# Attention and mixture-of-experts block on eight cores: a rearranged prologue, two column and slot orders, and two bank copies moved to VectorE

## The chip, the cores and the metric

The kernel runs on the 8 cores of one Trainium2 chip. Each core does two of the 16 sequences by itself, with no exchange between cores. The metric is the device time of one execution in microseconds, which is that of the slowest core.

## The reference

For x of shape (16, 512, 128):

```python
x = x + layernorm(attention(layernorm(x)))
x = x + layernorm(experts(layernorm(x)))
```

- attention: 16 heads of 64. q, k, v are products of the input with Wq, Wk, Wv; q and k are divided by their root mean square over the 64 columns of a head and multiplied by learned weights. Scores are q·k/8 plus a causal bias: minus the distance of query and key, times a slope of the head, times a gate of the key. The gate is the softplus of k against a unit vector u of the head. Softmax, product with v, product with Wproj.
- experts: a router picks 4 of 16 experts per token (2 of 4 groups kept, weights normalised), all experts are computed as `silu(x @ gate) * (x @ up) @ down`, weighed and summed, and a shared expert is added.

## The kernel before

A core does its two sequences (t = 0 and 1, 512 tokens each) as one software pipeline, and every engine has its own program; only semaphores order them. The core's program is a prologue, two iterations and a tail.

- **Pieces and banks.** TensorE's work outside the scores is cut into named pieces: `xT` (input turned), `qk0`/`qk1` (a chunk of 128 tokens of k or q for the first or second group of 8 heads; chunks 0 to 3 are k, 4 to 7 are q), `v0`/`v1`, `gl` (gate logits), `tq`/`tk` (a head pair of q or k turned), `al` (bias columns turned), `pv` (probabilities times v), `ty` (outputs turned), `gate`/`up`, `wT` (routing weights turned) and `wbc` (routing weights spread over the experts' rows). The order of the pieces is written out by hand in `PROLOGUE`, `FIRST_SLOTS` and `SECOND_SLOTS`; each piece takes the next of four PSUM banks in turn, and TensorE waits until the piece four places earlier has been taken out of its bank (`free_bank`).
- **Iteration.** Each of the 8 slots m of an iteration scores a head pair in three units, with `pv` of the pair before, and the slot's other pieces between or behind the units. fp32 products are split into a high and a low part, so that one product is three matmuls (L941 to L943, and L967 for the scores; L975 adds the bias).
- **Prologue of a core.** SyncE issues the loads in one queue, ScalarE a few small ones. VectorE normalises x (L1319); TensorE turns it (L1045); ScalarE and VectorE make its high and low part. Then come the eight chunks `qk0`. For each chunk ScalarE squares the bank (L767) and copies the bank out (L757), and VectorE sums the squares (L1414). After the fourth chunk VectorE takes the mean square (L1353), ScalarE a logarithm and an exponential, VectorE corrects the root (L1365 to L1368) and scales a head pair (L1427). Then `tk` and `tq` are turned, split into parts (L715, L720 on ScalarE, L1400, L1407 on VectorE), and the first scores start (L967).
- **Weights.** The first k and q weights are split into parts by ScalarE and VectorE. The other four chunks are split by GpSimd in `split_w1` (cast L600, subtraction L602), two early, two only after the bias columns are ready. GpSimd also fills pads (L571 to L573), computes four row patterns for the bias (L579) from a row of positions that is loaded to all partitions, and masks the probabilities (L592).
- **Bias columns.** `alibi_columns` is a chain of twelve short VectorE instructions (L1468 to L1485), each behind the one before; its end lets TensorE do `al` (L1037), and ScalarE's copy of that lets the scores of the next four head pairs start. It runs once in the prologue and once in slots 3 and 7 of t = 0.
- **Small weights.** The root-mean-square weights q_rms_w and k_rms_w are put into the four quarters of `wcol` by four DMAs of 64 elements each; VectorE's `query_scale` (L1327) waits for all four.

Of the kernel before, what the change touches and what calls it, by code (L numbers as in the profile page):

```python
# [15 lines left out]
P = 128  # L16
# [28 lines left out]
    [("ty", 5), ("gate", 8), ("up", 8), ("ty", 6), ("wT", 0), ("wbc", 0), ("wbc", 1), ("wbc", 2)],  # L45
# [15 lines left out]
EARLY_SPLITS = 2  # L61
# [51 lines left out]

def nth(t, off, per, i):

    return t * per + (off * per + i + 1)


def build(nc, x, Wq, Wk, Wv, WkT, Wproj, q_rms_w, k_rms_w, omega, u, router_wT, e_bias, gate_up_T, down_T,
# [29 lines left out]
    with ExitStack() as ctx:  # L149
# [31 lines left out]
        const = sb("consts", [P, P + NT + H + 2 * NT])  # L181
# [3 lines left out]
        row_coef = const[:, P + NT + H:P + NT + H + 2 * NT]  # L185
        ident_b = sb("ident_bf16", [P, P], BF16)
# [3 lines left out]
        wcol = sb("wcol", [2 * D, 2])  # L190
# [102 lines left out]
        rows_in = sem("rows_in")  # L293
        u_in = sem("u_in")
        small_in = sem("small_in")
# [209 lines left out]
        @block.sync  # L505
        def _(sp):
            sp.dma_start(xin[:, :, :], x_v[0]).then_inc(x_loaded, 16)
            sp.dma_start(w_raw[:, w_cols("k", 0)], Wk[:, 0:BANK]).then_inc(w_loaded["k", 0], 16)
            sp.dma_start(const[:, :], consts).then_inc(consts_in, 16)
            sp.dma_start(w_raw[:, w_cols("q", 0)], Wq[:, 0:BANK]).then_inc(w_loaded["q", 0], 16)  # L510
            for dst, src in [
                (wcol[0:D, 0:1], q_rms_w.rearrange("(d a) -> d a", a=1)),
                (wcol[D:2 * D, 0:1], q_rms_w.rearrange("(d a) -> d a", a=1)),
                (wcol[0:D, 1:2], k_rms_w.rearrange("(d a) -> d a", a=1)),
                (wcol[D:2 * D, 1:2], k_rms_w.rearrange("(d a) -> d a", a=1)),
            ]:
                sp.dma_start(dst, src).then_inc(small_in, 16)
            sp.dma_start(wkT, WkT).then_inc(wkT_in, 16)
            sp.dma_start(w_raw[:, w_cols("v", 0)], Wv[:, 0:BANK]).then_inc(w_loaded["v", 0], 16)
            for k, g in W_CHUNKS[3:]:  # L520
                src = {"q": Wq, "k": Wk, "v": Wv}[k]
                sp.dma_start(w_raw[:, w_cols(k, g)], src[:, g * BANK:(g + 1) * BANK]).then_inc(w_loaded[k, g], 16)
            for dst, c in zip(gu_raw, GU_PIECES):
                sp.dma_start(dst, gate_up_T[:, c]).then_inc(gu_in, 16)
            sp.dma_start(tri_f, tri_in.rearrange("p (e k) -> p e k", k=E)).then_inc(experts_in, 16)
            sp.dma_start(sel_f, sel_in).then_inc(experts_in, 16)
            for dst, src in [
                (rt[:, :], router_wT), (dn[:, :, :], down_T), (wp[:, :, :], Wproj),
                (ebias_b[:, :], e_bias.partition_broadcast(P)),
            ]:  # L530
                sp.dma_start(dst, src).then_inc(experts_in, 16)

            sp.wait_ge(xres_ready, 1)
            sp.dma_start(xin[:, :, :], x_v[1]).then_inc(x_loaded, 16)
            sp.wait_ge(out_ready, 1)
            sp.dma_start(out_v[0], normed[:, :, :]).then_inc(out_free, 16)
            for k, part in enumerate(OUT_PARTS):
                sp.wait_ge(late_ready, k + 1)
                m = slice(part.start, part.stop)
                sp.dma_start(out_v[1][:, m, :], out_last[:, m, :]).then_inc(out_free, 16)  # L540
            sp.wait_ge(out_free, 16 * (B - 1 + len(OUT_PARTS)))
# [3 lines left out]
        def _(pool):  # L545
# [10 lines left out]
            step(pool.memset(neg_half[:, :], -0.5))  # L556

# [12 lines left out]
            for g in range(2):  # L570
                pool.memset(vg[g][:, :, 0:HG * VW].rearrange("p n (h d) -> p n h d", d=VW)[:, :, :, D:VW], 1.0)  # L571
            pool.memset(wtok[:, :, :], 0.0)
            pool.memset(al[:, :, :], 0.0).then_inc(pads_ready, 1)  # L573
# [30 lines left out]
            def prologue():  # L604

                pool.wait_ge(rows_in, 32)
                alibi_row_pattern(0)
                for n, (k, g) in enumerate(W_CHUNKS[FAST_CHUNKS:]):
                    if n == EARLY_SPLITS:
                        pool.wait_ge(alibi_ready, 1)  # L610
                        for m in range(1, PAIRS // 2):
                            alibi_row_pattern(m)
                    split_w1(n, k, g)
# [42 lines left out]
        def _(act):  # L656
            for dst, src in [(u_heads[:, :], u), (wk_b[:, :], k_rms_w.partition_broadcast(H))]:
                act.dma_start(dst, src).then_inc(u_in, 16)
            act.dma_start(omega_b[:, :], omega.partition_broadcast(P)).then_inc(rows_in, 16)
            act.dma_start(rows_f[:, :], alibi_rows_in.partition_broadcast(P)).then_inc(rows_in, 16)  # L660
# [27 lines left out]
            def omega_softplus():  # L688

                act.wait_ge(rows_in, 32)  # L690
                act.activation(soft[:, 0, :], omega_b[:, :], ACT.Abs).then_inc(omega_exp, 1)
                act.wait_ge(omega_exp, 1)
                act.activation(soft[:, 1, :], soft[:, 0, :], ACT.Exp, scale=-1.0).then_inc(omega_exp, 1)
                act.wait_ge(omega_exp, 2)
                act.activation(soft[:, 2, :], soft[:, 1, :], ACT.Ln, bias=1.0).then_inc(omega_ln, 1)
# [56 lines left out]
            def evacuate_chunk(t, kind, i):  # L752

                g, off = int(kind[2]), offset(t, kind, i)
                if i == 0 and not first_head(t, off):
                    act.wait_ge(k_turned, nth(t, off, PAIRS, PAIRS // 2 * (g + 1) - 1 - PAIRS))
                act.activation((k_tok if is_k(i) else q_tok)[:, tile_of(i), g * HG:(g + 1) * HG, 0:D],  # L757
                               bank(t, kind, i)[:, :].rearrange("p (h d) -> p h d", d=D),
                               ACT.Copy).then_inc(qk_copied, 1)
# [9 lines left out]
            def piece(t, kind, i):  # L769
# [10 lines left out]
                if kind in ("qk0", "qk1"):  # L780
                    square(t, off, kind, i)
                    evacuate_chunk(t, kind, i)
# [14 lines left out]
                if kind == "xT":  # L797
                    act.wait_ge(xT_turned, nth(t, off, 1, 0))
                    if t == -1:
# [4 lines left out]
                        omega_softplus()  # L804
# [16 lines left out]
            def prologue():  # L821

                for kind, i in PROLOGUE:
# [445 lines left out]
        def _(dve):  # L1269
# [54 lines left out]
            def query_scale():  # L1324

                dve.wait_ge(small_in, 64)
# [18 lines left out]
            def gate_weights():  # L1345

                dve.wait_ge(wg_proj, 2)
                dve.tensor_scalar(wg[:, :], U_BANK[:, P:P + H], float(D) ** -0.5, None, ALU.mult).then_inc(wg_ready, 1)

# [256 lines left out]
            def piece(t, kind, i):  # L1606
# [6 lines left out]
                if kind in ("qk0", "qk1"):  # L1613
                    square_sums(t, off, int(kind[2]), i)
                if kind == "gl" and t >= 0:
# [50 lines left out]
            def iteration(t):  # L1666

                chain = route_chain(t, -1)
                for m in range(PAIRS):
# [4 lines left out]
                    for kind, i in others(t, m):  # L1674
                        piece(t, kind, i)
                        if kind == "tk":
                            if t + after < B and not late_scale:
                                scale_pair(t, after, pair, 1)
                                scale_pair(t, after, pair, 0)
                            if t == 0 and m == 3:  # L1680
                                alibi_columns(t, 0, 1)
                            if t == 0 and m == 7:
                                alibi_columns(t, 1, 0)
                            if t == 1 and m == 6:
# [239 lines left out]
```

## Time and profile before

| | us |
|---|---|
| median of 3 runs | 254.17 |
| lowest and highest run | 251.25, 254.44 |
| the profiled execution | 252.65 |
| span of its slowest core (core 1) | 250.9 |
| spans of its other cores | 246.6 to 249.6 |

The span runs from the first to the last instruction on a core; the profiled execution lies 1.75 us above the span of its slowest core. The profile is of core 1 where no other core is named. TensorE is busy for 90% of the span, VectorE for 71%, ScalarE for 57% and GpSimd for 24%; a TensorE matmul's end is modelled, so that a busy TensorE is not one at its peak.

### The profile page before, as it was taken

Reading aid. Unit: us, or ns where it says so; the run is one execution under the profiler, and the core shown is the slowest. Engines: PE = TensorE matmul, PEld = TensorE weight load, DVE = VectorE, ACT = ScalarE, POOL = GpSimd, SP = SyncE. Lnnn points to the kernel's source line nnn. Section 1 sums busy time; section 2 is a strip of 40 time slices with the busy share of each in tenths; the row PEclk is TensorE's granted clock in tenths of the full one; section 3 lists DMA queues with packets and bytes.
Section 4 is the critical chain, followed back from the end, with each engine's and each line's share of the span. In section 5 each row is a group of like instructions: output and inputs, shape, how many; then the busy total and the mean of one; then the engine's idle time right before and its main releaser. Section 6 shows DMA issues by size and latency. Waiting matters only on the chain.

```text
span 250.9 us, 6680 instructions; the slowest of 8 cores (246.6 to 250.9 us)
## 1 busy us (share of the span) xinstructions
PE 225.7 (90%) x2675; PEld 187.2 (75%) x2675; DVE 178.6 (71%) x491; ACT 144.0 (57%) x312; POOL 60.1 (24%) x114
## 2 busy tenths in 40 slices
PE   0488799999799999889999999999999899999892
PEld 0366478878498797677898787878768788998691
DVE  2669877859658767868726895888597568577943
ACT  3288788877658888649736759745454121425120
POOL 1433492321103311303021323303032012100232
PEclk9999999999799999999999999999999999999999
DMA  5399201000000000000000000000000000000011
GB/s 139 123 269 273 87 0 44 3 0 4 0 3 3 1 4 3 0 3 3 3 0 0 4 3 3 1 3 3 3 0 3 1 3 0 3 0 0 4 42 42
DMA packets 5550, 6.76 MB, mean 27 GB/s; under 512 B 1200, under 2 KB 3632, under 8 KB 5520
## 3 DMA queue, kind: packets, MB, share of 16 engines
q1 hardware_dynamic: 5168, 6.06, 8.5%
q8 instruction: 21, 0.34, 0.6%
q10 hardware_dynamic: 352, 0.28, 0.5%
q14 instruction: 9, 0.07, 0.1%
HBM read 5.82 MB, written 0.52 MB: 25 GB/s over the span
## 4 chain that ended last, share of the span: by engine, by line
PE 65%; DVE 18%; ACT 5%; DMA 4%; issue 4%; SPq 1%; POOL 1%; POOLq 0%; DVEq 0%; ACTq 0%
PE ps_work L998 14%; PE ps_scores L967 13%; PE ps_work L948 5%; PE ps_work L941 5%; PE ps_work L943 4%; PE ps_work L942 4%; DMA wcol<-in_k_rms_w 4%; PE ps_scores L975 3%; PE ps_work L1139 3%; PE ps_work L1079 3%; PE ps_work L1006 2%; DVE ssq L1414 2%; DVE qk L1427 2%; PE ps_work L1204 2%; PE ps_scores L1148 2%
## 5 line engine op out<-in xcount | busy, mean ns | idle before, releaser
L592 POOL TENSOR_SCALAR_AFFINE_SELECT probs<-probs 128x384 f32<-128x384 f32 x64 | 32.3, 536 | 106.4 <-ACT probs L705 106.4
L705 ACT ACTIVATE probs<-ps_scores 128x384 f32<-128x384 f32 (+1 forms) x96 | 43.7, 532 | 18.2 <-PE ps_scores L975 18.1
L998 PE MATMUL ps_work<-v,probs 128*64 128x66 f32 x1280 | 41.4, 225 | 0.4 <-DVE th L1592 0.4
L998 PEld LDWEIGHTS ps_work<-v,probs 128*64 128x64 f32 x1280 | 39.2, 139 | 3.4 <-issue 2.6
L967 PE MATMUL ps_scores<-q_lo,k_hi 64*128 64x256 f32 (+2 forms) x128 | 28.9, 446 | 0.1
L1414 DVE TENSOR_REDUCE ssq<-sq 128x8 f32<-128x512 f32 x32 | 21.3, 681 | 7.4 <-ACT sq L767 6.9
L1427 DVE TENSOR_TENSOR qk<-qk,rms 128x512 f32<-128x512 f32 x32 | 24.0, 787 | 0.1
L941 PE MATMUL ps_work<-w_lo,xT_hi 128*128 128x512 f32 x48 | 21.5, 449 | 1.3 <-ACT xT_hi L800 1.0
L767 ACT ACTIVATE sq<-ps_work 128x512 f32<-128x512 f32 x32 | 19.6, 613 | 3.8 <-DVE ssq L1414 2.3
L967 PE MATMUL ps_scores<-q_hi,k_hi 64*128 64x256 f32 (+2 forms) x128 | 21.2, 325 | 0.0
L967 PE MATMUL ps_scores<-q_hi,k_lo 64*128 64x256 f32 (+2 forms) x128 | 21.0, 323 | 0.0
L975 PE MATMUL ps_scores<-alibi_queries,alibi_keys 64*128 64x512 bf16 (+3 forms) x128 | 20.5, 314 | 0.0
L757 ACT ACTIVATE qk<-ps_work 128x512 f32<-128x512 f32 x32 | 19.8, 619 | 0.0
L942 PE MATMUL ps_work<-w_hi,xT_lo 128*128 128x512 f32 x48 | 19.6, 408 | 0.0
L943 PE MATMUL ps_work<-w_hi,xT_hi 128*128 128x512 f32 x48 | 19.5, 407 | 0.0
L948 PE MATMUL ps_work<-consts,qk 128*128 128x128 f32 x128 | 17.6, 279 | 2.0 <-DVE qk L1427 2.0
L967 PEld LDWEIGHTS ps_scores<-q_lo,k_hi 64*128 64x128 f32 x128 | 12.6, 193 | 7.9 <-issue 7.0
L715 ACT ACTIVATE q_hi<-ps_work,wqk 128x512 fp32r<-128x512 f32 x16 | 11.0, 690 | 12.4 <-PE ps_work L948 12.4
L1400 DVE SCALAR_TENSOR_TENSOR q_lo<-ps_work,wqk,q_hi 128x512 fp32r<-128x512 f32 x16 | 12.0, 748 | 8.1 <-ACT q_hi L715 8.1
L948 PEld LDWEIGHTS ps_work<-consts,qk 128*128 128x128 f32 x128 | 13.8, 141 | 3.6 <-issue 2.2
L1394 DVE TENSOR_TENSOR y_pair<-ps_work,rsum 128x256 f32<-128x256 f32 x32 | 13.6, 425 | 2.1
L1389 DVE RECIPROCAL rsum<-ps_work 128x4 f32<-128x4 f32 x32 | 5.7, 178 | 13.0 <-PE ps_work L998 12.8
(212 smaller groups left out, 466.0 us busy)
## 6 DMA issues: line engine op xcount, KB each, us to landing
hT<-in_gate_up_T SPq DMA_DIRECT2D x3, 256.0 KB, 6.6
dn<-in_down_T SPq DMA_DIRECT2D x1, 576.0 KB, 7.9
xin<-in_x SPq DMA_DIRECT2D x2, 256.0 KB, 3.6
hT<-in_Wk SPq DMA_DIRECT2D x2, 256.0 KB, 7.7
hT<-in_Wq SPq DMA_DIRECT2D x2, 256.0 KB, 9.5
probs<-in_WkT SPq DMA_DIRECT2D x1, 512.0 KB, 10.9
hT<-in_Wv SPq DMA_DIRECT2D x2, 256.0 KB, 10.9
wp<-in_Wproj SPq DMA_DIRECT2D x1, 512.0 KB, 8.4
```

The source lines that it names most:

```text
L592: last = pool.affine_select(out=v, in_=v, compare_op=ALU.is_ge, fill=0.0, base=0, pattern=[[0, len(cols)], [1, P]], channel_multiplier=-1)
L705: act.activation(pr[2 * (m % 2) + b][:, c0:c0 + n], ps_s[(3 * m + k) % 2][b][:, skipped:skipped + n], ACT.Exp).then_inc(exp_ready, 1)
L757: act.activation((k_tok if is_k(i) else q_tok)[:, tile_of(i), g * HG:(g + 1) * HG, 0:D], bank(t, kind, i)[:, :].rearrange("p (h d) -> p h ...
L941: pe.matmul(dst, lhs_hi, rhs_lo, start=True, stop=False)
L942: pe.matmul(dst, lhs_lo, rhs_hi, start=False, stop=False)
L943: return pe.matmul(dst, lhs_hi, rhs_hi, start=False, stop=True)
L948: last = pe.transpose(dst[:, n * P:(n + 1) * P], tok[:, n, 2 * m:2 * m + 2, :].rearrange("p h d -> p (h d)"), ident[:, :])
L967: pe.matmul(ps_s[n_unit % 2][b][:, c:c + n], lhs[half_of(b), keys], rhs[half_of(b), queries], start=lhs is kh and rhs is ql, stop=False)
L975: last.append(pe.matmul(ps_s[n_unit % 2][b][:, c + n - WIDTH[j]:c + n], alT[m // 4][half_of(b), keys], alQ[half_of(b), m % 4, T - WIDTH[j] ...
L998: last = pe.matmul(y[rows_, i * P:i * P + VW], pr[h % 4][:, at:at + P // 2], vg[g][:, j, c:c + VW], start=(j == 0), stop=(j == i))
L1414: dve.tensor_reduce(ssq[:, 1 - is_k(i), tile_of(i), :], sq[i % 2][:, :].rearrange("p (h d) -> p h d", d=D), AX_X, ALU.add).then_inc(ssq_re ...
L1427: dve.tensor_tensor(tokens, tokens, rms[:, g, :, 1 - is_q, in_group].unsqueeze(3).to_broadcast([P, NT, 2, D]), ALU.mult).then_inc(q_scaled ...
```

## The change

- **Loads.** The four DMAs of the root-mean-square weights go; the weights come as two more columns of the constants. SyncE waits for the first k weights before it issues the v weights, which now go ahead of the turned k weights (`wkT`). The row of positions moves from ScalarE's queue to SyncE's, behind all weight chunks.
- **GpSimd.** The pads are filled before the first layer norm, no longer between it and the identity's cast. All four weight splits run one after the other, ahead of the first row pattern; the wait for the bias columns now stands behind them.
- **ScalarE.** The softplus of omega runs before the prologue's pieces and waits for omega alone.
- **VectorE.** `copied_on_vector` is true for chunks 3 and 7 of the prologue's `qk0`. Their bank is copied out by VectorE (`copy_chunk`, behind the sum of squares, and for the last k and last q chunk also behind the mean square), no longer by ScalarE. ScalarE's copy of chunk 4 then waits for VectorE's copy of chunk 3, as both count on one semaphore.
- **Orders.** In slots 3 and 7 of t = 0 `alibi_columns` runs ahead of the two scalings of a head pair, not behind them. In the last slot of t = 1, `wT` goes ahead of `("up", 8)` and `("ty", 6)`.

```diff
-    [("ty", 5), ("gate", 8), ("up", 8), ("ty", 6), ("wT", 0), ("wbc", 0), ("wbc", 1), ("wbc", 2)],
+    [("ty", 5), ("gate", 8), ("wT", 0), ("up", 8), ("ty", 6), ("wbc", 0), ("wbc", 1), ("wbc", 2)],
...
+def copied_on_vector(t, i):
+    return t == -1 and i % 4 == 3
...
 sync:
-            for dst, src in [(wcol[0:D, 0:1], q_rms_w...), (wcol[D:2 * D, 0:1], q_rms_w...),
-                             (wcol[0:D, 1:2], k_rms_w...), (wcol[D:2 * D, 1:2], k_rms_w...)]:
-                sp.dma_start(dst, src).then_inc(small_in, 16)
+            sp.wait_ge(w_loaded["k", 0], 16)
+            sp.dma_start(w_raw[:, w_cols("v", 0)], Wv[:, 0:BANK]).then_inc(w_loaded["v", 0], 16)
             sp.dma_start(wkT, WkT).then_inc(wkT_in, 16)
-            sp.dma_start(w_raw[:, w_cols("v", 0)], Wv[:, 0:BANK]).then_inc(w_loaded["v", 0], 16)
             for k, g in W_CHUNKS[3:]:
...
+            sp.dma_start(rows_f[:, :], alibi_rows_in.partition_broadcast(P)).then_inc(rows_in, 16)
 gpsimd:
             step(pool.memset(neg_half[:, :], -0.5))
+            (the memsets of vg, wtok and al, which stood behind the power of u_norm)
...
-                pool.wait_ge(rows_in, 32)
-                alibi_row_pattern(0)
-                for n, (k, g) in enumerate(W_CHUNKS[FAST_CHUNKS:]):
-                    if n == EARLY_SPLITS:
-                        pool.wait_ge(alibi_ready, 1)
-                        for m in range(1, PAIRS // 2):
-                            alibi_row_pattern(m)
-                    split_w1(n, k, g)
+                for n, (k, g) in enumerate(W_CHUNKS[FAST_CHUNKS:]):
+                    split_w1(n, k, g)
+                pool.wait_ge(rows_in, 16)
+                alibi_row_pattern(0)
+                pool.wait_ge(alibi_ready, 1)
+                for m in range(1, PAIRS // 2):
+                    alibi_row_pattern(m)
 scalar:
+                if i and copied_on_vector(t, i - 1):
+                    act.wait_ge(qk_copied, nth(t, off, N_QK, i - 1))
...
-                    evacuate_chunk(t, kind, i)
+                    if not copied_on_vector(t, i):
+                        evacuate_chunk(t, kind, i)
...
+                omega_softplus()
                 for kind, i in PROLOGUE:
 vector:
+            def copy_chunk(t, off, i):
+                dve.wait_ge(qk_copied, nth(t, off, N_QK, i - 1))
+                dve.tensor_copy((k_tok if is_k(i) else q_tok)[:, tile_of(i), 0:HG, 0:D],
+                                bank(t, "qk0", i)[:, :].rearrange("p (h d) -> p h d", d=D)).then_inc(qk_copied, 1)
...
                     square_sums(t, off, int(kind[2]), i)
+                    if copied_on_vector(t, i):
+                        copy_chunk(t, off, i)
...
                         if kind == "tk":
-                            if t + after < B and not late_scale:
-                                scale_pair(t, after, pair, 1)
-                                scale_pair(t, after, pair, 0)
                             if t == 0 and m == 3:
                                 alibi_columns(t, 0, 1)
                             if t == 0 and m == 7:
                                 alibi_columns(t, 1, 0)
+                            if t + after < B and not late_scale:
+                                scale_pair(t, after, pair, 1)
+                                scale_pair(t, after, pair, 0)
```

## Rows read from the trace of the kernel before

**Rows 1.** All cores: span from first to last instruction, mean granted clock.

```profile
core 1: 250.9 us, clock 0.992
...
core 3: 249.6 us, clock 0.990
...
core 7: 247.4 us, clock 0.998
```

**Rows 2.** Timeline, TensorE, the first scores of cores 1, 3 and 7 (start, length).

```profile
29.34 0.50 PE L967 MATMUL ps_scores<-q_lo,k_hi 64*128 64x512 f32 x2
...
28.06 0.50 PE L967 MATMUL ps_scores<-q_lo,k_hi 64*128 64x512 f32 x2
...
27.41 0.50 PE L967 MATMUL ps_scores<-q_lo,k_hi 64*128 64x512 f32 x2
```

**Rows 3.** Busy time in windows (PE to POOL), then the granted clock: cores 1, 3.

```profile
66.00:68.00 2.00, 2.00 (x14) 1.17 (x10) 0.69 (x1) 1.58 (x4) 0.00 (x0) 0.50 0.00 0
...
235.00:240.00 5.00, 5.00 (x35) 5.00 (x35) 2.09 (x7) 1.50 (x4) 2.09 (x4) 0.75 0.03 8
```

**Rows 4.** Timeline, core 1: bias columns, slots 3 and 7, masks in last slot.

```profile
60.83 1.28 DVE L1427 TENSOR_TENSOR qk<-qk,rms 128x512 f32<-128x512 f32 x2
...
61.56 1.90 POOL L592 TENSOR_SCALAR_AFFINE_SELECT probs<-probs 128x384 f32<-128x384 f32 x4 [7.96 <-ACT probs L705]
...
64.99 0.38 PE L1037 MATMUL ps_work<-ident_bf,alibi_tok 128*128 128x128 bf16 x4 [1.73 <-DVE alibi_tok L1485]
...
103.31 1.60 DVE L1427 TENSOR_TENSOR qk<-qk,rms 128x512 f32<-128x512 f32 x2
...
107.55 0.38 PE L1037 MATMUL ps_work<-ident_bf,alibi_tok 128*128 128x128 bf16 x4 [2.00 <-DVE alibi_tok L1485]
...
192.72 1.49 POOL L592 TENSOR_SCALAR_AFFINE_SELECT probs<-probs 128x384 f32<-128x384 f32 x4 [6.84 <-ACT probs L705]
```

**Rows 5.** Timeline, core 1: first and last of the prologue's twelve bias-column instructions.

```profile
26.49 0.18 DVE L1468 SCALAR_TENSOR_TENSOR gz<-gz,gsp 128x32 f32<-128x32 f32 x1
...
28.26 0.46 DVE L1485 TENSOR_TENSOR alibi_tok<-alibi_rest,alibi_tok 128x32 bf16<-128x32 f32 x2
```

**Rows 6.** Timeline, core 1: the routing weights' turn in the last slot.

```profile
193.46 0.60 ACT L750 ACTIVATE th<-ps_work 128x512 f32<-128x512 f32 x1
...
194.40 0.60 PE L1102 MATMUL ps_work<-consts,wtok 128*96 128x128 f32 x4
...
195.82 0.94 PE L1107 MATMUL ps_work<-wT,sel 96*128 96x512 f32 x3 [0.82 <-ACT wT L819]
```

**Rows 7.** Groups by form: VectorE's copy of a bank, ScalarE's copy of one.

```profile
L1638 DVE COPY v<-ps_work 128x512 f32<-128x512 f32 x5 | 3.5, 692 | 0.1
...
L757 ACT ACTIVATE qk<-ps_work 128x512 f32<-128x512 f32 x8 | 4.8, 600 | 0.0
```

**Rows 8.** Timeline, core 7: mean square and root of the k chunks.

```profile
17.99 0.59 ACT L757 ACTIVATE qk<-ps_work 128x512 f32<-128x512 f32 x1
...
18.03 0.18 DVE L1353 TENSOR_SCALAR msq<-ssq 128x32 f32<-128x32 f32 x1
...
18.99 0.19 DVE L1365 SCALAR_TENSOR_TENSOR ms_fix<-ms_inv 128x32 f32<-128x32 f32 x1
```

**Rows 9.** Timeline, core 1: the same two VectorE instructions, and GpSimd's subtraction.

```profile
17.86 1.27 POOL L602 TENSOR_TENSOR w_lo<-hT,w_hi 128x512 fp32r<-128x512 f32 x1
...
17.87 1.30 DVE L1353 TENSOR_SCALAR msq<-ssq 128x32 f32<-128x32 f32 x1
...
19.86 1.24 DVE L1365 SCALAR_TENSOR_TENSOR ms_fix<-ms_inv 128x32 f32<-128x32 f32 x1
```

**Rows 10.** Timeline, VectorE: small-weights wait (core 1), first norm (core 3), later norm (core 1).

```profile
14.31 0.16 DVE L1327 SCALAR_TENSOR_TENSOR wqk<-wcol 128x1 f32<-128x1 f32 x1 [2.10 <-DMA wcol<-in_k_rms_w]
...
7.59 1.77 DVE L1319 TENSOR_SCALAR normed<-xin,ln_mean_var,ln_rstd 128x128 f32<-128x128 f32 x4 [0.97 <-POOL ln_rstd L564]
...
64.66 1.11 DVE L1291 TENSOR_SCALAR normed<-xin,ln_mean_var,ln_rstd 128x128 f32<-128x128 f32 x4
```

## The prediction and its working

> **What bounds the kernel now.** I read the view of the cores first. Core 1 is the slowest with 250.9, core 3 has 249.6, core 7 247.4 [rows 1]. The reader is to ask where 3.5 us between cores with the same work come from. The timeline of TensorE answers: the first scores start at 29.34 on core 1, 28.06 on core 3, 27.41 on core 7 [rows 2]. From there to the end core 7 takes 247.4 - 27.41 = 219.99, core 1 221.56, core 3 221.54. So all cores take 220.0 and two of them 1.55 more. The windows show that addition: TensorE runs at half of its granted clock (1.2 instead of 2.4 GHz) at 66 to 68 on core 1, and for half of 235 to 240 on core 3 [rows 3]. On core 1 the fall comes just behind an idle time of 1.73 at L1037 [rows 4]. The model is therefore: time = start of the first scores + 219.99 + 1.55 where the clock falls once, on the worst core, + 1.75 (the profiled 252.65 less the span of 250.9). The median of the runs, 254.17, lies 1.52 above the profiled execution, about one such fall.
>
> Behind the first scores TensorE is busy nearly throughout, so there only its own waits count: 1.73 and 2.00 for the bias columns [rows 4] and 0.82 for the routing weights [rows 6]. Ahead of them VectorE's chain counts (mean square, root, scaling, parts, bias columns): what it gains or loses moves the first scores.
>
> **The prologue, part by part.** The slowest core after the change decides, and core 1 need not be it. Core 1 loses 2.10 waiting for the small weights [rows 10] (partly hidden, as the sums behind it wait for chunks) and 1.30 - 0.18 = 1.12 and 1.24 - 0.19 = 1.05 in two instructions that begin beside GpSimd's subtractions [rows 8, 9]. Two of core 1's three losses should go, because the splits come earlier and the small DMAs are gone: 29.34 - 1.12 - 1.05 = 27.2, a little less with the wait. So I sum from core 3, which starts at 28.06 and has least to get back.
>
> - *Pads.* They no longer lie in GpSimd beside the first norm, which takes 1.77 on core 3 against 1.11 later [rows 10]: between 0 and -0.66; I take -0.3.
> - *Copy of chunk 3.* Before, ScalarE copied chunk 4 from 17.99 on (0.59), right beside the mean square at 18.03, and the correction came at 18.99, 1.00 after that copy began [rows 8]. Now VectorE copies chunk 3 behind the mean square, taking 0.69 [rows 7] (ScalarE's 0.60 goes away but is not the later one), and ScalarE's chunk-4 copy, with the logarithm, the exponential and the next squares queued behind it, waits for that. From 18.13 the copy ends at 18.82, the chunk-4 copy begins at 18.85, the correction at 19.85: +0.86. With ScalarE's queue shifted otherwise it lies between 0 and 0.9; I take 0.86, as the rows give each step.
> - *Copy of chunk 7.* VectorE is unbroken from there to the first scores, so nothing hides it: 0.60 to 0.69 [rows 7]; I take 0.65.
> - *Small weights, omega, SyncE's wait.* The four DMAs go (gain counted above, none on core 3). Omega's softplus comes where ScalarE waits for its first weights; SyncE waits for k weights that are the second load in its queue, and everything behind it (v weights, `wkT`, the other chunks, the rows, the expert weights) waits too, but those loads were held up before by the four small ones. I cost both at 0. If that cover is missing, the nearest price is the 2.10 wait for a late small load [rows 10]; a gain of the same size from earlier chunks is not excluded, but VectorE's chain, not a weight, ended last.
> - *Splits ahead of the row patterns.* The pattern for the first scores is needed only at their bias, some 10 us after the last of the four chunks should be split: 0. GpSimd's two late splits leave the stretch behind the first scores, where TensorE did not wait for them: 0.
>
> First scores of core 3: 28.06 - 0.3 + 0.86 + 0.65 = 29.3. Ends: 28.06 - 0.66 + 0 + 0.60 = 28.0 and 28.06 + 0.9 + 0.69 = 29.65. Cores without a loss of their own, as core 7, come to 28.6.
>
> **The iterations.** In slot 3 the two scalings run from 60.83 for 1.28, then the chain, and TensorE starts at 64.99 [rows 4]. Undisturbed, the chain takes 28.26 + 0.46 - 26.49 = 2.23 [rows 5]; 60.83 + 1.28 + 2.23 = 64.34, so 0.52 was lost beside the masks, which began at 61.56 and took 1.90 instead of 1.49 [rows 4]. With the chain first its end comes at 60.83 + 2.23 = 63.06 undisturbed, 63.58 with the same 0.52: a gain of 1.28. If the masks hold the chain up for all of their 1.49, it ends at 64.55: 0.3. I take 1.0, nearer to the first, as 0.52 is what was measured. In slot 7 the scalings take 1.60, the gain is at most that; with the masks in the way the chain ends at 103.31 + 2.23 + 1.49 = 107.03 instead of about 107.42: 0.39. I take 1.0 again. The scalings come later by one chain (2.23), but they are for the pair two slots on: a slot of slack hides that, and if it did not, up to 2.23 would come back as a wait for `tk`.
>
> Here a rule stands against the change's gain. What the rows show: L1353 began 0.01 after GpSimd's subtraction of 1.27 and took 1.30 instead of 0.18 [rows 8, 9]. The Trainium skill, "SBUF — State Buffer", section "Who interferes with whom", says that VectorE and GpSimd share a port pair under an exclusive lock, and that the later of two contending instructions is held for the whole of the other. The prologue's rows agree with that rule. In slot 3 they agree only in part: the masks there grew from 1.49 to 1.90, and VectorE lost 0.52.
>
> *Routing weights.* `wT` moves ahead of `up` 8 and `ty` 6. ScalarE copies it behind the activation that ends at 194.06 [rows 6], so its copy of 0.6 ends at some 194.65 and the two moved pieces cover the rest: the wait of 0.82 goes but for what the engines' hand-over takes. From 0 to -0.77; I take -0.6.
>
> **Sum.** 29.3 + 219.99 + 1.55 - 1.0 - 1.0 - 0.6 = 248.25, + 1.75 = 250.0: 2.65 below the profiled 252.65, 1.6% below the median of 254.17. The 1.55 stays, since core 3 loses its clock at the tail, which nothing here touches. With all terms at their ends: 247.6 to 252.2.
>
> **Rivals.**
> - *B, the copies are hidden.* If ScalarE, freed of two copies of 0.60 [rows 7], is the later one at the roots, VectorE's two copies cost nothing: 250.0 - 0.86 - 0.65 = 248.5. For it: the correction waits for ScalarE's root. Against: the chain behind chunk 7 shows no gap.
> - *E, the worst core loses no clock.* The idle of 1.73 ahead of core 1's fall shrinks, and cores with no fall at all exist [rows 1, 3]: 250.0 - 1.55 = 248.4. Against it: core 3's fall came at the tail without a bias column near.
> - *C, a strict lock at slots 3 and 7.* The chain put first runs into the masks and is held for all of them: gains of 0.3 and 0.39 instead of 1.0 each: 251.3. For it: L1353; against it: the 0.52. This is what the quoted section of the skill would give.
> - *D, slower than before.* GpSimd's four splits, now back to back, run beside VectorE's first parts, sums, mean squares and corrections. Each subtraction that holds an instruction costs about 1.1 [rows 9]; a cast of some 0.6 would cost about 0.4 (estimate, in proportion). All four of each: 4.4 + 1.6 = 6.0, or 256.0. It passes the profiled 252.65 from the third subtraction on and the median with the fourth. For it: two of two subtractions hit on core 1. Against it: earlier splits fall where VectorE itself waits [rows 10], and core 7's same instructions show no loss [rows 8].
> - *The change does not do what it says*: that the two engines count on one semaphore so ordered that VectorE waits for ScalarE's chunk 2 and 6 first. ScalarE is done with those by then; it costs nothing and goes into A.
>
> **How the numbers follow.** A, my forecast, 250.0: 0.46. B 0.18, E 0.12, C 0.17, D 0.07. Lower end: all terms at their lower ends and no fall of the clock, 247.6 - 1.55 = 246.1. Upper end: C with the first scores at 29.65 and one held instruction of 1.1, 251.3 + 0.35 + 1.1 = 252.8. About 2 in 10 are left out: D, and mishaps in loads. A measurement of this kernel tells about 2% from no change, here 249.09 and 259.25. Faster than that are B and E for the most part (0.28) and a quarter of A (0.12): 0.40. Slower is only a D with further waits: 0.03. The rest, 0.57, is within 2%.
>
> **What would show it.** Right: the first scores of cores 2 to 7 later by about 1, core 1's earlier by about a half or more; two VectorE copies of about 0.69; on core 7 the correction 1.8 behind the mean square instead of 0.96; no wait for the small weights; the wait at L1037 down from 1.73 and 2.00 to 0.7 and 1.0, that ahead of L1107 near 0; no half clock at 66 to 68 on core 1. Wrong: first scores not later (B); the chain's instructions stretched beside masks (C); corrections of 1.2 on several cores (D). What would make the whole wrong is a core whose loads now come late: a new idle time at the first weights, ahead of everything that I summed.

## The result and the profile after

| | before | changed |
|---|---|---|
| median, us | 252.12 (20 runs, the first three among them) | 249.50 (20 runs) |
| lowest, us | 251.17 | 248.88 |
| the profiled execution, us | 252.65 | 249.31 |

The ratio of the times is 0.9888, with a 95% interval of 0.9862 to 0.9913: 1.1% faster, less than the 2% named above, but clear of no change. The forecast was 250.0. One of the 20 executions of each kernel took about 275 us, in the changed one with a mean granted clock of 0.81 to 0.86 on the four cores of one die; the ratios, spans and clock shares below leave such executions out, the median times do not.

Below, a core "falls" where its granted clock goes to half (0.50: 1.2 instead of 2.4 GHz) for a stretch. First the spans and the mean granted clock, against [rows 1]:

```profile
core 1: 245.7 us, clock 0.996
...
core 3: 246.9 us, clock 0.983
...
core 5: 247.6 us, clock 0.984
...
core 7: 245.7 us, clock 0.996
```

The start of the first scores on the same cores (timeline of TensorE), against [rows 2]:

```profile
28.78 0.50 PE L967 MATMUL ps_scores<-q_lo,k_hi 64*128 64x512 f32 x2
...
30.00 0.73 PE L967 MATMUL ps_scores<-q_lo,k_hi 64*128 64x512 f32 x2
...
30.53 0.79 PE L967 MATMUL ps_scores<-q_lo,k_hi 64*128 64x512 f32 x2
...
29.03 0.50 PE L967 MATMUL ps_scores<-q_lo,k_hi 64*128 64x512 f32 x2
```

Subtract the one from the other. From first scores to the end core 1 takes 245.7 - 28.78 = 216.9, core 5 217.1, core 7 216.7, where a core without a fall of the clock took 220.0 before. The iterations gave 3.1. The first scores of cores 3, 5 and 7 come 1.6 to 3.0 later than before (27.51 on core 5 before), which takes half of that and more back. On cores 3 and 5 they take 0.73 and 0.79 instead of 0.50: there TensorE is at half clock. The windows of core 5 show since when (length, then busy time of TensorE, its weight loads, VectorE, ScalarE and GpSimd, then the granted clock, the DMA share and GB/s):

```profile
22.00:24.00 2.00, 0.95 (x6) 0.46 (x4) 1.83 (x5) 1.33 (x4) 0.00 (x0) 1.00 0.93 283
24.00:26.00 2.00, 1.35 (x3) 0.59 (x3) 1.90 (x8) 1.67 (x6) 0.00 (x0) 0.68 0.44 167
26.00:28.00 2.00, 1.50 (x6) 1.43 (x7) 1.83 (x10) 0.70 (x2) 0.00 (x0) 0.50 0.01 4
28.00:30.00 2.00, 2.00 (x7) 1.19 (x6) 1.97 (x6) 0.92 (x2) 1.40 (x2) 0.50 0.00 0
30.00:32.00 2.00, 2.00 (x15) 1.38 (x14) 0.51 (x1) 1.09 (x2) 1.81 (x2) 0.62 0.03 8
```

Cores 3 to 6 all show it, and none of them falls again later. Before, no core fell there. Cores 0 and 2, which keep their clock in the prologue, fall in the tail (0.66 over 230 to 235), as core 3 did before [rows 3].

The timeline of core 7, undisturbed, shows the prologue's steps, against [rows 8, 9]:

```profile
17.11 0.18 DVE L1359 TENSOR_SCALAR msq<-ssq 128x32 f32<-128x32 f32 x1
17.21 0.68 DVE L1353 COPY qk<-ps_work 128x512 f32<-128x512 f32 x1
...
17.92 0.60 ACT L756 ACTIVATE qk<-ps_work 128x512 f32<-128x512 f32 x1
...
18.93 0.28 DVE L1371 SCALAR_TENSOR_TENSOR ms_fix<-ms_inv 128x32 f32<-128x32 f32 x1 [0.28 <-ACT ms_inv L678]
...
19.25 1.35 POOL L601 TENSOR_TENSOR w_lo<-hT,w_hi 128x512 fp32r<-128x512 f32 x1
...
19.48 1.17 DVE L1374 SCALAR_TENSOR_TENSOR rms<-ms_fix,ms_inv 128x32 f32<-128x32 f32 x1
```

ScalarE's copy of chunk 4 (L756) begins at 17.92, right behind VectorE's copy, and the correction comes 18.93 - 17.11 = 1.82 behind the mean square instead of 0.96: +0.86. Then L1374, an instruction of 0.19 on core 5, takes 1.17: it begins beside GpSimd's fourth subtraction and ends with it. This is the loss that core 1 had before [rows 9], now on a core whose corrections had none [rows 8]. Cores 1 and 4 show it too, with 1.24 and 1.16 in one correction. The Trainium skill, "SBUF — State Buffer", section "Who interferes with whom", has the later of two contending instructions held for the whole of the other; this row agrees.

TensorE of core 7 in the same stretch has two long waits where it had one of 1.65 before:

```profile
24.25 0.50 PE L941 MATMUL ps_work<-w_lo,xT_hi 128*128 128x512 f32 x1 [1.40 <-DVE qk L1353]
...
26.41 0.63 PE L948 MATMUL ps_work<-consts,qk 128*128 128x128 f32 x4 [1.20 <-DVE qk L1433]
```

The first is the second piece of v: it takes the bank of chunk 7, which VectorE now empties, late in its queue.

The iterations, on core 1, against [rows 4, 6]:

```profile
60.17 0.18 DVE L1474 SCALAR_TENSOR_TENSOR gz<-gz,gsp 128x32 f32<-128x32 f32 x1
...
60.91 1.52 POOL L591 TENSOR_SCALAR_AFFINE_SELECT probs<-probs 128x384 f32<-128x384 f32 x4 [7.95 <-ACT probs L702]
...
62.66 0.44 DVE L1491 TENSOR_TENSOR alibi_tok<-alibi_rest,alibi_tok 128x32 bf16<-128x32 f32 x2
...
62.92 1.30 DVE L1433 TENSOR_TENSOR qk<-qk,rms 128x512 f32<-128x512 f32 x2
...
63.25 0.38 PE L1037 MATMUL ps_work<-ident_bf,alibi_tok 128*128 128x128 bf16 x4 [0.63 <-DVE alibi_tok L1491]
...
102.95 0.38 PE L1037 MATMUL ps_work<-ident_bf,alibi_tok 128*128 128x128 bf16 x4 [0.69 <-DVE alibi_tok L1491]
...
189.33 0.59 ACT L818 ACTIVATE wT<-ps_work 96x512 fp32r<-96x512 f32 x1
...
190.21 1.29 PE L1107 MATMUL ps_work<-wT,sel 96*128 96x512 f32 x3
```

The waits fell from 1.73 to 0.63, from 2.00 to 0.69, and from 0.82 to none: 1.10 + 1.31 + 0.82 = 3.2. The chain beside the masks took 62.66 + 0.44 - 60.17 = 2.93 against 2.23 undisturbed [rows 5].

### The profile page after: what moved, and what is told of

Same layout as the page of the kernel before. It is cut to its first block, busy times and chain, and to the rows that moved or that the text cites. A ratio compares the mean times of both kernels' runs of the same rounds, so it can differ in the third digit from the quotient of the medians.

```text
span 247.6 us, 6675 instructions; the slowest of 8 cores (245.7 to 247.6 us)
## 1 busy us (share of the span) xinstructions
PE 226.2 (91%) x2675; PEld 188.0 (76%) x2675; DVE 177.9 (72%) x493; ACT 143.4 (58%) x310; POOL 59.8 (24%) x114
## 4 chain that ended last, share of the span: by engine, by line
PE 67%; DVE 18%; ACT 6%; issue 4%; DMA 2%; POOL 2%; POOLq 0%; DVEq 0%; ACTq 0%
PE ps_work L998 14%; PE ps_scores L967 13%; PE ps_work L941 6%; PE ps_work L948 6%; PE ps_work L943 5%; PE ps_work L942 5%; PE ps_work L1139 3%; PE ps_scores L975 3%; PE ps_work L1079 3%; DVE ssq L1420 2%; DMA xin<-in_x 2%; PE ps_work L1006 2%; PE ps_work L1204 2%; PE ps_scores L1148 2%; ACT probs L702 1%
## 5 line engine op out<-in xcount | busy, mean ns | idle before, releaser
L998 PE MATMUL ps_work<-v,probs 128*64 128x66 f32 x1280 | 40.9, 223 | 0.4 <-DVE th L1598 0.4
L998 PEld LDWEIGHTS ps_work<-v,probs 128*64 128x64 f32 x1280 | 38.6, 138 | 3.2 <-issue 2.4
L941 PE MATMUL ps_work<-w_lo,xT_hi 128*128 128x512 f32 x48 | 22.1, 460 | 2.3 <-DVE qk L1353 1.4
L1433 DVE TENSOR_TENSOR qk<-qk,rms 128x512 f32<-128x512 f32 x32 | 22.5, 742 | 0.1
L942 PE MATMUL ps_work<-w_hi,xT_lo 128*128 128x512 f32 x48 | 20.3, 423 | 0.0
L943 PE MATMUL ps_work<-w_hi,xT_hi 128*128 128x512 f32 x48 | 20.2, 421 | 0.0
L975 PE MATMUL ps_scores<-alibi_queries,alibi_keys 64*128 64x512 bf16 (+3 forms) x128 | 20.0, 307 | 0.0
L948 PE MATMUL ps_work<-consts,qk 128*128 128x128 f32 x128 | 18.1, 284 | 1.5 <-DVE qk L1433 1.5
L756 ACT ACTIVATE qk<-ps_work 128x512 f32<-128x512 f32 x30 | 18.6, 620 | 1.0 <-DVE qk L1353 1.0
L941 PEld LDWEIGHTS ps_work<-w_lo,xT_hi 128*128 128x128 f32 x48 | 9.8, 204 | 5.4 <-DVE qk L1353 1.8
```

The source lines that it names most:

```text
L941: pe.matmul(dst, lhs_hi, rhs_lo, start=True, stop=False)
L942: pe.matmul(dst, lhs_lo, rhs_hi, start=False, stop=False)
L943: return pe.matmul(dst, lhs_hi, rhs_hi, start=False, stop=True)
L948: last = pe.transpose(dst[:, n * P:(n + 1) * P], tok[:, n, 2 * m:2 * m + 2, :].rearrange("p h d -> p (h d)"), ident[:, :])
L975: last.append(pe.matmul(ps_s[n_unit % 2][b][:, c + n - WIDTH[j]:c + n], alT[m // 4][half_of(b), keys], alQ[half_of(b), m % 4, T - WIDTH[j] ...
L998: last = pe.matmul(y[rows_, i * P:i * P + VW], pr[h % 4][:, at:at + P // 2], vg[g][:, j, c:c + VW], start=(j == 0), stop=(j == i))
```

## The experiments

Theory 1: the gain lies in the two orders behind the first scores; VectorE's copies and the early splits cost time ahead of them, the copies also by the clock. Rivals: the loads and the copies carry the gain, or the copies are hidden. In the table "first scores" is the mean of the eight cores in the profiled execution, "typical core" the median span of all cores and runs, and "clock kept" the share of these cores with a mean granted clock of at least 0.994 (a fall of 3.4 us, as core 0 shows in the tail, takes about 0.007 off the mean). All times in us. Each ratio is to the kernel before as measured beside that group of runs; its median was 251.93 to 254.00, so tenths of a microsecond between kernels of different groups are not shown.

| kernel | time | ratio to before (95%) | first scores | typical core | clock kept |
|---|---|---|---|---|---|
| before | 252.12 | 1 | 27.76 | 249.1 | 0.17 |
| changed | 249.50 | 0.9888 (0.9862 to 0.9913) | 29.09 | 246.7 | 0.28 |
| e1 changed, ScalarE copies | 247.74 | 0.9805 (0.9751 to 0.9858) | 27.44 | 244.6 | 0.56 |
| e2 changed, old orders | 254.57 | 1.0083 (1.0048 to 1.0118) | 29.24 | 251.4 | 0.05 |
| e3 before, bias columns first | 249.83 | 0.9885 (0.9836 to 0.9935) | 27.62 | 245.5 | 0.65 |
| e4 before, wT early | 253.12 | 1.0004 (0.9965 to 1.0042) | 27.46 | 248.7 | 0.07 |
| e5 changed, copy of chunk 3 only | 248.12 | 0.9804 (0.9746 to 0.9863) | 28.48 | 245.1 | 0.44 |
| e6 changed, copy of chunk 7 only | 248.77 | 0.9812 (0.9749 to 0.9875) | 28.68 | 246.0 | 0.16 |
| e7 as e1, old splits | 247.55 | 0.9771 (0.9721 to 0.9821) | 26.41 | 244.6 | 0.44 |
| e8 as e1, root first | 247.69 | 0.9781 (0.9731 to 0.9832) | 27.11 | 244.8 | 0.42 |
| e9 before, both orders | 248.71 | 0.9862 (0.9820 to 0.9903) | 27.52 | 245.6 | 0.52 |
| e10 changed, filled waits | 248.69 | 0.9858 (0.9809 to 0.9906) | 28.37 | 245.4 | 0.72 |
| e11 as e7, root first | 247.70 | 0.9823 (0.9774 to 0.9871) | 26.64 | 244.5 | 0.45 |
| e12 as e7, filled tail wait | 246.30 | 0.9745 (0.9716 to 0.9775) | 26.52 | 243.5 | 0.98 |

**The copies undone (e1).**

```diff
-    return t == -1 and i % 4 == 3
+    return False
```

> The changed kernel, but ScalarE copies chunks 3 and 7 out of the bank again. Theory 1, VectorE's two copies lie on the path of the prologue: the correction comes 0.9 to 1.0 behind the mean square instead of 1.8 to 2.1, k's low part follows the second mean square 0.6 earlier, first scores of core 0 at 26.1 instead of 27.58, the time 1.5 lower: 248.0. If the half clock that cores 3 to 6 show at 24 to 31 in the changed kernel comes from TensorE waiting for these copies (1.4 at L941), it goes too and is worth up to 1.5 more: 246.5. Rival, the copies are hidden or pay because ScalarE is freed: the time stays at 249.5 or rises by up to 1, ScalarE being the later one at the roots.

The time fell by 1.8. On core 0 the correction comes 18.69 - 17.33 = 1.36 behind the mean square, 2.12 in the changed kernel, though not the 0.9 to 1.0 forecast; its first scores come at 27.11, not 26.1, as its first products also start 0.4 later in this execution. And the wait for the bank of chunk 7 is down from 1.40 to 0.35 (core 7):

```profile
22.14 0.50 PE L941 MATMUL ps_work<-w_lo,xT_hi 128*128 128x512 f32 x1 [0.35 <-ACT qk L756]
...
24.75 0.63 PE L948 MATMUL ps_work<-consts,qk 128*128 128x128 f32 x4 [1.65 <-DVE qk L1433]
```

First scores come 1.65 earlier. Two cores of eight still show half clock at 24 to 29, so the copies were not its only cause. The rival, that the copies are hidden, falls.

**The orders undone, or alone (e2, e3, e4, e9).** In e2 the two loops of slots 3 and 7 and the last slot are as before; e3, e4 and e9 put one or both into the kernel before:

```diff
 e3:
+                            if t == 0 and m == 3:
+                                alibi_columns(t, 0, 1)
+                            if t == 0 and m == 7:
+                                alibi_columns(t, 1, 0)
                             if t + after < B and not late_scale:
                                 scale_pair(t, after, pair, 1)
                                 scale_pair(t, after, pair, 0)
-                            if t == 0 and m == 3:
-                                alibi_columns(t, 0, 1)
-                            if t == 0 and m == 7:
-                                alibi_columns(t, 1, 0)
 e4:
-    [("ty", 5), ("gate", 8), ("up", 8), ("ty", 6), ("wT", 0), ("wbc", 0), ("wbc", 1), ("wbc", 2)],
+    [("ty", 5), ("gate", 8), ("wT", 0), ("up", 8), ("ty", 6), ("wbc", 0), ("wbc", 1), ("wbc", 2)],
```

> The changed kernel with both orders as before (bias columns behind the scalings, wT behind up 8 and ty 6). Theory 1, all of the gain behind the first scores is in these two: the waits at L1037 come back to 3.7 in sum and the one ahead of L1107 to 0.8, the stretch from first scores to end on a core without a fall of the clock is 220.0 again instead of 216.8, the time 249.5 + 3.2 = 252.7, no better than before. Rival, the earlier splits and loads of the prologue carry part of the gain: 251.0 to 252.

> The kernel before with the bias columns ahead of the scalings in slots 3 and 7 and nothing else. Theory 1, this order is worth 2.4: waits at L1037 fall from 3.7 to about 1.3, the time 2.4 under the kernel before run beside it, a ratio of 0.990. Rival, the late scalings give part of it back at tk or at the next slot: a gain of 1.0 to 1.5, ratio 0.995.

> The kernel before with wT ahead of up 8 and ty 6 and nothing else. Theory 1: the wait of 0.8 ahead of L1107 goes and nothing comes in its place, the time 0.8 lower, ratio 0.997. Rival, the moved up 8 delays the last products by as much: no wait there, but no lower time, ratio 1.000.

> The kernel before with both orders of the change (bias columns ahead of the scalings in slots 3 and 7, wT early) and nothing of its prologue. Theory 1: first scores as in the kernel before (26.6 to 29), the stretch behind them 216.8 where the clock does not fall, so that the typical core takes 0.7 less than with the bias columns' order alone (245.5 as median of all cores) and 1.8 less than in the changed kernel (246.7); time of the slowest core 249.0 or a little below, as its clock still falls at 225 to 240. Rival, the new prologue carries part of the gain of the change: 250.5 or more.

e2 is slower than the kernel before: without the orders the change loses 0.8%. Its waits, as a list of TensorE's waits by cause (sum, times, longest), core 3:

```profile
PE ps_work L1037 <- DVE alibi_tok L1491: 3.7, 2, 2.0
...
PE ps_work L1107 <- ACT wT L818: 0.8, 1, 0.8
```

From first scores to the end this core takes 249.2 - 29.10 = 220.1, as before. It is worse than forecast (252.7), since seven of its cores fall at 22 to 31 and five fall at 64 to 72, behind the wait of slot 3, four of them for the second time. Core 4, the slowest (253.8), falls a third time in the tail. e3 alone gives as much as the whole change (0.9885 and 0.9888). Core 4, which keeps its clock, takes 245.3 - 27.77 = 217.5, 2.4 less than 220.0:

```profile
core 4: 245.3 us, clock 0.998
...
27.77 0.51 PE L967 MATMUL ps_scores<-q_lo,k_hi 64*128 64x512 f32 x2
```

e9 takes 216.9 to 217.0 on cores 0, 4 and 5, and with a ratio of 0.9862 it is no slower than the changed kernel (the intervals overlap), so the rival that the new prologue carries part of the gain falls. Its typical core did not come out 0.7 below that of e3 as forecast (245.6 and 245.5), as fewer cores kept their clock (0.52 and 0.65). e4 is a miss: the wait is gone and core 3, which keeps its clock, takes 248.0 - 28.68 = 219.3, 0.7 less. But the other seven cores lose clock (four of them in the tail, three behind the wait of 2.0 in slot 7), and the time stays. Why fewer cores keep their clock than before (0.07 and 0.17 over all runs) is open.

**One copy each (e5, e6).**

```diff
-    return t == -1 and i % 4 == 3
+    return t == -1 and i == 3
```

> The changed kernel with only chunk 3 copied by VectorE, chunk 7 by ScalarE. Theory 1: the correction of k's root stays 1.8 behind the mean square, first scores 0.6 earlier than in the changed kernel where no clock falls ahead of them (core 0 at 27.0), time 248.9. The half clock at 22 to 31 becomes rarer, as TensorE no longer waits 1.4 for the copy of chunk 7. Rival, the falls come from the new order of loads and splits: as many cores show them as in the changed kernel (4 of 8), time 249.3.

> The changed kernel with only chunk 7 copied by VectorE, chunk 3 by ScalarE. Theory 1: the correction comes about 1.0 behind the mean square, first scores 0.86 earlier (26.7 on an undisturbed core), the wait of 1.4 at L941 for VectorE's copy stays, and with it half clocks at 22 to 31 on some cores; time 248.6. Rival: the chunk-3 copy alone makes the difference of 1.8 to the kernel with both copies on ScalarE, time 247.7.

Each copy alone costs 1.0 to 1.24 at the first scores (28.48 and 28.68 against 27.44), and both together 1.65, what the falls add included. On the cores without a fall there they come at 27.6 to 28.8, later than the forecast 27.0 and 26.7. With the copy of chunk 7 TensorE's wait of 1.39 for it is there on core 1, as forecast; with the copy of chunk 3 alone it is gone. But five cores of eight show half clock at 22 to 30 in either, so that the forecast for e5 missed, and the wait for that bank is not the only cause. Over all runs the clock is kept on 0.44 of the cores in e5 and on 0.16 in e6. The intervals of e1, e5 and e6 overlap, so their order by time isn't shown.

**The splits (e7, e8, e11).** e7 adds to e1:

```diff
                 for n, (k, g) in enumerate(W_CHUNKS[FAST_CHUNKS:]):
+                    if n == 2:
+                        pool.wait_ge(rows_in, 16)
+                        alibi_row_pattern(0)
+                        pool.wait_ge(alibi_ready, 1)
+                        for m in range(1, PAIRS // 2):
+                            alibi_row_pattern(m)
                     split_w1(n, k, g)
```

So two splits are early and two late as before, but the first row pattern, which stood ahead of all splits before, comes behind the early two. e8 puts `roots` ahead of ScalarE's copy of chunk 4 in e1, and e11 does the same in e7.

> The changed kernel with both copies on ScalarE and GpSimd's splits as before, two ahead of the first row pattern and two behind the bias columns. Theory 1: two subtractions of 1.3 fewer run beside VectorE's sums, slopes and corrections, so that first scores come 0.5 to 1.0 earlier than with all four ahead (26.3 to 26.8 instead of 27.1 to 27.8), nothing behind them is lost, time 247.0. Rival, the late splits return as waits behind the first scores (first masks at 34 taking 1.2 a mask): 247.7 or more.

> The changed kernel with both copies on ScalarE and its logarithm and exponential for k's root ahead of its copy of chunk 4. Theory 1, the correction waits for ScalarE, and of its 0.96 behind the mean square 0.5 is that copy: correction 0.5 behind the mean square, first scores 0.4 earlier than with the copy first, time 247.4. Rival, the sum of chunk 4 on VectorE (0.69) lies between in any case and TensorE waits for the bank of chunk 4 instead: time unchanged at 247.7.

> The changed kernel with both copies on ScalarE, the splits as before (two early, two late) and k's root ahead of ScalarE's copy of chunk 4. Theory 1: first scores 0.3 earlier than with the splits alone, 25.3 to 26.6, typical core 244.3; time 247.2, still set by the core whose clock falls at 225 to 235. Rival: nothing gained over 247.55.

In e7 the second subtraction is over at 14.15 on core 1, and none of the corrections is held (all 0.19 instead of 1.24 for one of them in the changed kernel):

```profile
12.86 1.29 POOL L601 TENSOR_TENSOR w_lo<-hT,w_hi 128x512 fp32r<-128x512 f32 x1
...
17.13 0.19 DVE L1372 SCALAR_TENSOR_TENSOR ms_fix<-ms_inv 128x32 f32<-128x32 f32 x1
17.35 0.19 DVE L1374 TENSOR_TENSOR ms_fix<-ms_fix,msq 128x32 f32<-128x32 f32 x1
17.58 0.19 DVE L1375 SCALAR_TENSOR_TENSOR rms<-ms_fix,ms_inv 128x32 f32<-128x32 f32 x1
```

First scores are 1.0 earlier than in e1, nothing is lost behind them (242.4 - 25.54 = 216.9 on core 1), yet the time moves by 0.2 only: in each of its six runs the slowest core is one that lost clock (0.986 to 0.991 over the span), in the profiled one in the tail. Over all runs the cores that kept their clock have a median span of 243.1, against 244.2 in e1. The root first gains nothing that can be told (247.69 and 247.70).

**The clock (e10, e12).** Products that nobody reads are put into TensorE's waits: e10 in the changed kernel, e12 in e7.

```diff
 e10, ahead of each piece of the prologue:
+                    for n in range({("v0", 1): 5, ("tq", 0): 4}.get((kind, i), 0)):
+                        pe.matmul(ps_s[1][1][:, :], xT_hi[:, 0:P], w_hi[:, w_cols("k", 0)], start=True, stop=True)
                     piece(-1, kind, i)
 e12, in the tail:
                 for b in range(len(LATE_BANKS)):
+                    for n in range(8 if b == len(LATE_BANKS) - 1 else 0):
+                        pe.matmul(ps_s[1][1][:, 0:HT], gu_hi[:, 0:P], xnT_hi[:, 0:HT], start=True, stop=True)
                     late_broadcast(1, b)
```

> The changed kernel with nine products of 128x512 that nobody reads (into a bank of the scores that is still free) put on TensorE: five ahead of the second v chunk, where it waits 1.4 for VectorE's copy of chunk 7, and four ahead of q's turn, where it waits 1.2 for the scaling. Each takes 0.23 at full clock, so they lie in waits. If the half clock at 22 to 31 follows from TensorE's waits there, it is gone on nearly all cores and the first scores of those cores come 1.0 to 1.5 earlier: typical core 245.8 instead of 246.7, time 248.5. Rival, the waits have no part in it: as many cores with half clock, times of 249.5 or above by the time of the products that don't fit into the waits.

> The changed kernel with both copies on ScalarE and the splits as before (247.55 so far), and eight products of 128x256 that nobody reads on TensorE, in the tail ahead of the broadcast of the routing weights that waits 1.02 for VectorE. Each takes 0.12 at full clock, 1.0 in all. If the half clock at 230 to 235 that about half of the cores show follows from that wait, it is gone, the stretch behind the first scores is 216.9 on nearly all cores and the slowest core no longer one with a fall there: time 246.3. Rival, it does not follow from this wait: as many cores with half clock at 225 to 240, and the time at 247.5 or above.

Counting cores with half clock at 22 to 32 in the profiled executions: 4 in the changed kernel, 7, 5 and 5 in e2, e5 and e6, which have one or both copies (21 of 32), and 2, 0, 1, 0, 1 in e1, e8, e7, e11 and e12, which have none (4 of 40). In e10, with both copies, no core shows it, and over all runs the clock is kept on 0.72 of the cores instead of 0.28; the ratios of the two kernels overlap. Core 5 of e10, TensorE: the fillers are L1113, and the waits behind them shrink to 0.16 and 0.26; its windows:

```profile
22.11 1.32 PE L1113 MATMUL ps_scores<-w_hi,xT_hi 128*128 128x512 f32 x5
23.59 0.50 PE L941 MATMUL ps_work<-w_lo,xT_hi 128*128 128x512 f32 x1 [0.16 <-DVE qk L1355]
...
24.39 1.09 PE L1113 MATMUL ps_scores<-w_hi,xT_hi 128*128 128x512 f32 x4
25.75 0.63 PE L948 MATMUL ps_work<-consts,qk 128*128 128x128 f32 x4 [0.26 <-DVE qk L1435]
```

```profile
24.00:26.00 2.00, 1.74 (x10) 1.15 (x9) 1.83 (x8) 1.36 (x4) 0.00 (x0) 1.00 0.01 0
26.00:28.00 2.00, 1.93 (x13) 1.34 (x12) 1.86 (x10) 1.48 (x3) 0.15 (x1) 1.00 0.01 4
```

In the tail of e7 the fall begins behind one wait of 1.02 (core 5, ending at 230.24). All eight cores have this wait, and three of them fall behind it:

```profile
230.24 0.58 PE L1195 MATMUL ps_work<-wT,sel 96*128 96x256 f32 x1 [1.02 <-DVE hT L1789]
```

```profile
229.00:230.00 1.00, 0.22 (x2) 0.01 (x1) 0.96 (x8) 0.00 (x0) 0.03 (x1) 1.00 0.00 0
230.00:231.00 1.00, 0.76 (x3) 0.76 (x4) 1.00 (x4) 0.00 (x0) 0.92 (x2) 0.51 0.00 0
```

and in e12, with the eight fillers (L1256) in that wait, core 0 has the clock at 1.00 over 230 to 235:

```profile
228.22 1.11 PE L1256 MATMUL ps_scores<-xnT_hi,gu_hi 128*128 128x256 f32 x8
229.41 0.38 PE L1195 MATMUL ps_work<-wT,sel 96*128 96x256 f32 x1
```

```profile
230.00:235.00 5.00, 5.00 (x47) 5.00 (x46) 2.84 (x11) 1.51 (x4) 2.09 (x4) 1.00 0.03 8
```

In the profiled execution of e12 no core falls in the tail. The clock is kept on 0.98 of the cores instead of 0.44, and the time is 246.30 as forecast: 3.2 below the changed kernel, 2.5% below the one before, the best here.

## Why the prediction came out, and where its steps failed

The total was met (249.50 for 250.0, a gain of 3.3 on the profiled execution for 2.65), but two steps failed and offset each other, so that it came out this near is partly luck. The first scores show it: forecast about 1 later on cores 2 to 7, they come 0.6 earlier on core 2 and 1.6 to 3.0 later on cores 3 to 7.

- *The orders* held. Slot 3 gave 1.10 and slot 7 1.31 for 1.0 each, and the wait for wT fell by 0.82 for 0.6 (0.7 in the stretch behind the first scores, by e4): 3.2 for 2.6. Rival C, the strict lock, asked for a chain held for all of the masks' 1.49; it lost 0.70 beside them.
- *The copies* held as terms: 0.86 for 0.86, and on core 7 the second correction comes 24.90 - 23.42 = 1.48 behind its mean square, before 0.89: +0.59 for 0.65. Over all runs the cores that kept their clock have a median span of 245.6, in e1 244.2: 1.4 for the two terms' 1.5. Rival B falls with e1.
- *The pads* were sized too low: the first norm takes 1.12 on core 3 instead of 1.77, -0.65 for -0.3. The first products start at 10.11 instead of 11.70 there, and 0.9 earlier on the mean of the eight cores (10.13 for 11.07). On core 3 two things are in it besides the norm: x lands 0.5 earlier in this execution, and VectorE's first weight split (L1307) takes 0.68 instead of 1.52, beside which GpSimd's first row pattern ran before. The sum had no term for the latter.
- *The splits* failed. "Earlier splits fall where VectorE itself waits" was the argument against D. On core 7 the second subtraction ends at 16.70, where it ended at 16.44 before, since GpSimd still waits for the loads of the first two chunks, and the fourth ends at 20.60, beside the correction. The sum had 0 for this. e7 against e1 prices the two later splits moved ahead at 1.0 on the first scores. That is D's mechanism at a size that the gain of the orders covers.
- *The clock* failed: "The 1.55 stays, since core 3 loses its clock at the tail, which nothing here touches". The change did touch it. The model's count was short from the start: in the profile before, cores 4 and 5 take 221.6 and 221.4 behind their first scores too, with falls in the tail like core 3's, so that four cores of eight had the 1.55, not two. With the copies TensorE waits longer ahead of the first scores, at the bank of chunk 7 among others, waits that the sum didn't hold; four cores fell there instead, none of them again in the tail. e10, which fills these waits, has no fall there. Core 5: first scores 30.53 for the forecast 29.3 on the slowest core, then 217.1 for 218.9 with the fall in it. The errors of +1.2 and -1.9 nearly cancel. Rival E was right about the stretch behind the first scores, where the worst core lost no clock, and wrong about the time, as it lost it ahead of them.

Put together by the means of the first scores: the loads, the pads, the softplus of omega and the place of the first row pattern bring 27.8 to 26.4 (e7), the early splits take back 1.0 (e1, 27.4), the copies 1.65 with their falls (29.1). What each of the first four is worth was not tried apart.

## What to carry to other kernels

Split a bundle before you judge it: here one order gave as much as the whole change, and the moved copies cost 1.8. When a copy out of a bank is handed to another engine, ask besides that engine's queue who takes the bank next, since the copy's place in the queue becomes a wait there. And read the granted clock per core and window: here a wait of about 1 us cost 1.5 more behind it on some cores, and a single such core sets the time.

## What the chip showed that was not expected

- A single wait of 1.02 in the tail of e7 was followed by 3.4 us at 1.2 GHz on three of eight cores (over all runs about half of the cores lost clock), and filling it with products of about the same length kept 2.4 GHz on 0.98 of them. The Trainium skill, "TensorE: Matmul & The Clock Gate", section "A second HAM failure mode: psum-queue depth-cycling", tells of a kernel in which TensorE idles briefly between groups of matmuls so often that its clock swings between the two levels. These runs agree in the swing; single waits of 1.02 to 2.00, in the tail, the prologue and slots 3 and 7, stood ahead of the falls read here.
- Most kernels' times were set by which core fell, not by the typical one: in e7 first scores 1.0 earlier moved the time by 0.2, until e12 took the fall in the tail away.
